# Shared-key attention: two probability tiles turned back to back, scores after them, masks after both copies

### What does this kernel compute?

```python
# NH = 32 query heads, KVH = 8 key heads, HD = 16; 4 batches, 512 queries, 1024 keys
q = hidden_state @ Wq + bq            # (b, kvh, 4, 512, 16) after reshape
k = encoder_hidden_state @ Wk + bk    # (b, kvh, 1024, 16)
v = encoder_hidden_state @ Wv + bv
scores = jnp.einsum('bkgld,bksd->bkgls', q, k) * scale
scores = scores + encoder_attention_mask[:, :, None, :, :]
attn = jax.nn.softmax(scores, axis=-1)
out = jnp.einsum('bkgls,bksd->bkgld', attn, v)
out = out.transpose(0, 3, 1, 2, 4).reshape(b, l, H)
```

### What does the change do?

On the tensor engine the scores move from between the two turns of a slot to behind the second one, and the output turns of slots 5 and 7 go ahead of the scores. On the vector engine the loop over the slot's two tiles is split in two: both copies first, then both masks. The scalar engine's order stays.

```diff
@@ unit (tensor engine)
                                 turn_probs(n, 2 * h - 4 + e, first)
                         elif not first:
                             turn_probs(n - 1, TILES - 4 + 2 * h + e, False)
-                        if e == 0 and main:
-                            scores(i, p, h, first)
-                        if e == 0 and h == 5 and not first:
-                            out_token_major(n - 1)
-                        if e == 0 and h == 7 and not first:
-                            out_feature_major(n - 1)
+                    if h == 5 and not first:
+                        out_token_major(n - 1)
+                    if h == 7 and not first:
+                        out_feature_major(n - 1)
+                    if main:
+                        scores(i, p, h, first)
                     if h < 4:
                         if not first:
                             weigh(n - 1, 1 - p, 2 + h // 2, h % 2, False)
@@ vector engine
                         at = TILES * n + 2 * h - 4 + e
                         if 0 <= at < TILES * UNITS and at % TILES not in ACT_BOTH:
                             take(*divmod(at, TILES))
+                    for e in range(2):
                         if n < UNITS:
                             mask_scores(n, 2 * h + e)
```

### Where does the old version spend its time?

How to read it: one execution, slowest core, us unless ns; L and a number is a source line. 1 busy time by engine, 2 the same in 40 slices (tenths; PEclk the granted TensorE clock), 3 DMA queues, 4 the chain that set the end, 5 groups by cost and what they waited for, 6 DMA issues and landing times. The chain is left out here.

```text
span 5554.7 us, 77072 instructions
## 1 busy us (share of the span) xinstructions
PE 4667.1 (84%) x27936; PEld 2917.8 (53%) x27936; DVE 3255.4 (59%) x4583; ACT 2308.9 (42%) x3559; POOL 1864.0 (34%) x1671
## 2 busy tenths in 40 slices
PE   8995899879967999699789999998676876867866
PEld 7884444358853443588667777776332332323322
DVE  2112777545436776355278888886558277285284
ACT  2112577722224777232278888886111111101101
POOL 1104577744335776444410000001332142141240
PEclk9997899989987999899899999999898988988898
DMA  5443333123223332222311111111200000000000
GB/s 209 151 150 112 95 107 92 56 94 99 87 77 106 92 104 64 84 91 94 108 53 34 48 29 48 29 30 57 94 0 0 0 0 0 0 0 0 0 0 30
DMA packets 207180, 350.68 MB, mean 63 GB/s; under 512 B 34192, under 2 KB 77584, under 8 KB 204272
## 3 DMA queue, kind: packets, MB, share of 16 engines
q1 hardware_dynamic: 206832, 345.88, 19.6%
HBM read 247.18 MB, written 98.57 MB: 62 GB/s over the span
## 5 line engine op out<-in xcount | busy, mean ns | idle before, releaser
L730 DVE CUSTOM_DVE_ANT_0 at_unused<-at_score,at_mask 128x1024 f32<-128x1024 f32 x512 | 606.9, 1215 | 293.5 <-PE at_score L556 236.4
L711 ACT ACTIVATE at_probs_t<-at_flat,at_key_bias 128x512 f32<-128x512 f32 x1024 | 648.2, 684 | 265.0 <-PE at_flat L574 251.2
L642 POOL TENSOR_TENSOR at_pair<-at_probs_t 128x512 f32<-128x512 f32 x512 | 641.3, 1285 | 159.6 <-ACT at_probs_t L711 148.8
L1037 DVE CUSTOM_DVE_ANT_0 at_probs<-at_score,at_mask 128x1024 f32<-128x1024 f32 x512 | 617.2, 1220 | 106.0 <-PE at_score L888 79.8
L903 PE MATMUL at_half<-at_ident,at_probs 128*128 128x128 f32 x4096 | 564.4, 282 | 58.3 <-issue 44.3
L996 ACT ACTIVATE at_probs<-at_probs,at_low 128x1024 f32<-128x1024 f32 x512 | 594.1, 1161 | 0.2 <-DVE at_low L1037 0.2
L903 PEld LDWEIGHTS at_half<-at_ident,at_probs 128*128 128x128 f32 x4096 | 449.2, 143 | 186.1 <-DVE at_probs_t L1027 95.1
L1723 PE MATMUL mix_bank<-mix_xn,mix_gather 128*128 128x512 f32 x512 | 335.8, 749 | 208.1 <-POOL mix_xn L1857 207.7
L1925 DVE TENSOR_TENSOR_SCAN mix_xa<-mix_w_t,mix_s,mix_mixed 128x512 f32<-128x512 f32 x256 | 463.6, 1816 | 0.0
L574 PE MATMUL at_flat<-at_q_st,at_k_st 128*128 128x512 f32 x1024 | 422.2, 454 | 31.6 <-ACT at_probs_t L711 18.3
L1857 POOL TENSOR_TENSOR mix_xn<-mix_r_t,mix_xa 128x512 f32<-128x512 f32 x256 | 314.4, 1230 | 367.0 <-PE mix_bank L1723 234.9
(11 more groups left out here) (246 smaller groups left out, 9004.6 us busy)
## 6 DMA issues: line engine op xcount, KB each, us to landing
at_k_st<-spill_k SPq DMA_DIRECT2D x384, 128.0 KB, 2.6
at_q_st<-spill_q SPq DMA_DIRECT2D x576, 64.0 KB, 2.2
ff_w_fc<-in_w_fc SPq DMA_DIRECT2D x128, 256.0 KB, 2.6
ff_w_pr<-in_w_pr SPq DMA_DIRECT2D x128, 256.0 KB, 2.9
spill_k<-kv_k_hi SPq DMA_DIRECT2D x72, 256.0 KB, 2.0
spill_k<-kv_k_lo SPq DMA_DIRECT2D x72, 256.0 KB, 2.3
spill_v<-kv_v_st SPq DMA_DIRECT2D x72, 256.0 KB, 2.0
at_v<-spill_v SPq DMA_DIRECT2D x32, 512.0 KB, 4.4
```

The source lines that it names most:

```text
L642: last = pool.tensor_tensor(pair[(4 * n + kp) % 3][:, j, :], probs_t[2 * kp % 4][:, j, :], probs_t[(2 * kp + 1) % 4][:, j, :], ALU.add)
L711: act.activation(probs_t[k % 4][:, j, :], flat[j % 2][:, :], ACT.Exp, bias=key_bias[:, col:col + 1], scale=-1.0).then_inc(s_exp, 1)
L730: dve.tensor_tensor_reduce(out=unused[t % 2][:, :], in0=buffer(n, t)[:, :], in1=mask[b % 2][:, :], scale=1.0, scalar=3.0e38, op0=ALU.add, ...
L1037: dve.tensor_tensor_reduce(out=probs[t % RING][:, :], in0=score[:, t % 2, :], in1=mask[b % 2][:, t // HPG, :], scale=1.0, scalar=3.0e38, o ...
```

### How fast was the old version?

| what | before |
|---|---|
| time, median of 3 runs (range) | 5567.97 us (5561.89 to 5585.83) |
| profiled execution: time, span | 5556.47 us, 5554.7 us |
| busy over the span: PE, DVE, ACT | 4667.1 us (84%), 3255.4 us (59%), 2308.9 us (42%) |
| turns L903, mean of one block (4,096 of them) | 282 ns, 564.4 us, idle 58.3 us (MATMUL) |
| masks L1037, mean of one (512) | 1220 ns, 617.2 us, idle 106.0 us |
| vector copies L1027, mean of one (416) | 687 ns, 285.8 us, idle 85.8 us |
| scalar copies L992, mean of one (608) | 589 ns, 347.8 us, idle 159.3 us |
| once per unit: reciprocal L1051, division L1053, output turns L926 and L932 | 0.25, 0.69, 0.66 and 0.66 us |

### What was predicted before the run?

The prediction took a loop of waits through tensor and vector engine as the bound: slots grow from 4.13 to 5.1 us, 0.97 us over 256 slots is 248 us, 5568 + 248 = 5816 us, 8 times in 10 between 5765 and 5865.

### Faster or slower?

The edit cost 5.2% of the run time.

The changed kernel takes 5861.33 us (median of 4 runs, 5859.24 to 5871.42) against 5567.33 us before (4 runs, 5561.89 to 5585.83): a ratio of 1.0525, 95% interval 1.0498 to 1.0553, 294 us slower.

A forecast was written before the change was run, and what follows sets the result against it.

The forecast's parts named there:

- the bare wait: Shared-key attention: back-to-back turns merely expose the second's wait for the first's copy, wherever masks stand; 0.40 us before; no chance given.
- The bound moves from the tensor engine to a loop through two engines: Shared-key attention: tensor engine, busy 1,000.95 of some 1,065 us, stops being the limit; waits between tensor and vector engine set the time.
- The new slot: Shared-key attention: scores, two masks, copy and second turn in a row, 4.95 us, at most 5.23, taken as 5.1.
- The slot before, 4.13 us: Shared-key attention, 32 units of 8 slots: a slot of the old kernel takes about 4.13 us.
- growth of 248 us: Shared-key attention: each slot grows from 4.13 to 5.1 us, 0.97 us, over 256 slots 248 us.
- The value products and the first turn hide beside the masks: Tensor engine in a slot: this work, 2.2 us, fits beside the vector engine's masks and no longer counts.
- A tensor engine with more idle time could be granted less clock: Shared-key attention: a lower clock could lengthen the 1.8 us of tensor engine work per slot; no total or chance given.
- The strongest way to the other side: Early copy exchanges only the wait; back-to-back scores and value products close gaps: about 5,530 us; faster by over 0.5%: 0.03.
- the 6% of gaps: Tensor engine in the shared-key attention: its remaining idle share, which back-to-back scores and value products might close, giving about 5,530 us.

### Why the kernel became slower, and what the prediction had of it

The main cause is the order that the change gives the tensor engine, together with a copy that stands behind two masks on the vector engine. The scores of a slot need three things in a row: both masks of the slot before (2.3 us until the copy starts, since the score buffer holds one slot), then the vector engine's copy of the first turn's half (0.69 us), then the second turn (1.09 us); with the scores themselves (0.73 us) an ordinary slot, one without work done once per unit, lasts 4.83 us, where it took 3.72 to 3.80 us before. What shows it: with the changed tensor engine left as it was and that one copy moved ahead of the second mask, the kernel took 5719.61 us instead of 5861.33, and an ordinary slot 4.30 us. The rest, about half of the loss, is read from the trace of that kernel and was not taken away by a run: in an ordinary slot there the tensor engine still stands 0.35 us before the second turn, which takes 1.25 us instead of 1.09. That is the bare wait of two turns back to back, the second for the copies of the first; these 0.51 us are about the distance from 3.72 to 3.80 us up to 4.30.

- *The bound moves from the tensor engine to a loop through two engines.* Right. The turns wait 269.5 us for vector copies, the masks 299.7 us for scores; the tensor engine is busy 1045 us in a window of 1365 us, before 1001 of 1065.
- *The new slot: a loop of 4.95 us less about 0.1 of overlap, and at most 0.28 us for the work once per unit, taken as 5.1.* Right, and a little high: an ordinary slot is 4.83 us, the work once per unit adds 0.23 us to a slot, and the median steps from one slot's scores to the next's average 5.06 us over a unit.
- *The slot before, 4.13 us.* This term was mis-sized, and with it the growth of 248 us. The 4.13 is the stage's length over 256 slots, and holds a stop of about 3 us that the tensor engine makes once in two units, where its program's loop goes round, and the start of the stage; the loop sum of 5.1 holds neither. The step from a unit's last slot to the next unit is 3.2 us longer at such a place in both kernels: 7.37 against 4.16 us before, 8.04 against 4.88 after. That the durations of a slot's instructions add up to about 4.13 us as well was misleading: they overlap, and from start to start an ordinary slot took 3.72 to 3.80 us. The median steps, which hold no stop, average 3.92 us before, so 5.06 - 3.92 = 1.14 us is lost per slot, 292 us over 256. The 4.13 was 0.21 us too long and the 5.1 0.04 too long; over 256 slots that makes some 44 us, about what the forecast of 5816 lacks to the measured 5861, which lies near the top of the range. The stop in the kernel before, and in the changed one (timeline of the tensor engine):

```profile
3243.86 1.08 PE L918 MATMUL at_head_out<-at_probs_t,at_v 128*32 128x128 f32 x32
3247.90 1.09 PE L903 MATMUL at_half<-at_ident,at_probs 128*128 128x128 f32 x8 [2.96 <-issue]
```

```profile
3292.97 1.08 PE L918 MATMUL at_head_out<-at_probs_t,at_v 128*32 128x128 f32 x32
3297.30 1.09 PE L903 MATMUL at_half<-at_ident,at_probs 128*128 128x128 f32 x8 [3.25 <-issue]
3298.73 1.89 PE L903 MATMUL at_half<-at_ident,at_probs 128*128 128x128 f32 x8 [0.35 <-DVE at_probs_t L1027]
```

  The tensor engine waits for nothing that the profile shows ("issue"). There are 14 such stops in the stage of either kernel, as many as the 15 rounds of the program's loop have ways back. In each of them one packet of instructions, 16 KB, starts in the DMA queues 0.2 to 0.8 us after the stop began, where the whole stage has some 140 such packets; for which engine a packet is, the trace does not say. The Trainium skill, "Runtime: NRT & Kernel Launch", section "Instruction fetch mechanics", says that a taken branch out of the window fetched ahead stalls the engine until the target is fetched. The place and the packets agree with that; no run without the loop was made, so the cause is not shown.
- *The value products and the first turn hide beside the masks.* Right: in the changed kernel's trace, after the scores of 3261.58 us, both are done by 3264.35 us, and the tensor engine then idles 1.04 us before the second turn. The vector engine took its queue in order: behind the second mask, the copy starts at 3264.64 us on data that was ready about 0.8 us earlier. The Trainium skill, "PSUM — Partial Sum Buffer", section "Engine vs sequencer instructions", calls the vector engine's queue strictly first in, first out; the trace agrees.
- *A tensor engine with more idle time could be granted less clock.* It was, and it matters little. The granted clock is 0.95 over the stage, 0.98 before. After the stop of 3.25 us shown above one turn still took 1.09 us, and the next, from 3298.73 us, 1.89 us: from 3298.7 to 3302.0 us the granted clock was 0.53, about the lower of the two levels (1.2 of 2.4 GHz). But ordinary slots run at full clock in both kernels (turns of 1.09 us; granted clock 1.00 from 3255.7 to 3292.0 us of the changed kernel), and the median steps already hold 292 us of the loss. All that lies beyond them (clock, stops, start) adds 0.29 us to a slot after and 0.23 before, some 15 us over the stage, of which the clock's share was not measured by itself. The stage grew by 305 us in the two profiled executions, which are 315 us apart in all; the medians differ by 294.
- *The strongest way to the other side, that the copy finds the vector engine free early.* It did not happen: in the changed kernel's slot the copy came after both masks. Moving it between them gave back 142 of the 294 us; the rest of the loss stayed, since the second turn then still waits for that copy and, in two slots of a unit, for the scalar engine's, which there stands behind work that this engine does once per unit. The time given for that other side, 5,530 us, does not follow from the 6% of gaps it names: 6% of 1,065 us is 64 us, which would leave about 5,504.

Both halves of the change lose alone as well. With only the tensor engine's new order the kernel took 5966.98 us, as the slot's own second copy then stands between the masks and inside the loop. With only the vector engine's new order it took 5664.36 us, as the masks then wait for a half that is turned behind the scores. Within the new order of the tensor engine the new order of the vector engine is worth 106 us. So the bare wait of turns put back to back is not the whole of the loss: by it alone, the place of a copy among the masks would have changed nothing, and it changed 142 and 106 us.

### What carries over to other kernels?

Where two engines pass single buffers to and fro, add up the loop from one instance of an instruction to its next, through each queue in program order, and compare it with the busiest engine's work: a reordering that adds no work still costs the difference. An instruction on which another engine waits should not stand behind long ones of its queue whose result is needed later. And compare like with like: a slot summed from instructions goes against the median slot of the trace, not against the stage's length over its slots, which holds every stop in between.

### What did the runs show of the hardware?

The tensor engine stood about 3 us each time its program's loop over two units went round (2.96 and 3.25 us in the rows above), with nothing to wait for in the profile, and the step there was 3.2 us longer before and after. The changed kernel leaves the engine idle more than a fifth of the stage, and still none of this stop was hidden.
